# Two layers of graph attention: transposes three steps behind the scores, side work laid anew

### Which function is being tuned?

```python
def attention_0(h, adj):                 # layer 0
    q, k, v = heads(h @ Wq + bq), heads(h @ Wk + bk), heads(h @ Wv + bv)
    s = einsum('bhqd,bhkd->bhqk', q, k) / sqrt(32) + beta * adj
    s = where(adj > 0, s, -9e15)
    return merge(einsum('bhqk,bhkd->bhqd', softmax(s), v))

def attention_1(h, adj):                 # layer 1, bias = adj + adj
    q, k, v = heads(h @ Wq.T), heads(h @ Wk.T), heads(h @ Wv.T + bv)
    s = einsum('bqhd,bkhd->bhqk', q, k) * 384 ** -0.5 + 2 * adj
    s = where(any(s != 0, axis=-1), s, -inf)
    return merge(einsum('bhqk,bkhd->bqhd', nan_to_num(softmax(s)), v)) @ Wo.T + bo

x = x + attention_0(relu(layernorm(x)), adj)
x = x + attention_1(relu(layernorm(x)), adj)
```

### What was edited?

Transposes come three steps behind the scores and not two, VectorE's copies four and not three, both now set per layer. The weighings come one step later, and the copy of their result too. `WAYS` says for each of the 16 tiles of a group who turns it: in layer 0 ScalarE now copies 7 of 12 and VectorE 5 (before 8 and 4); layer 1 stays at 9 and 3, in another order. The side tasks get other steps and banks, and most run all nine matmuls in one step. GpSimd's bias and row-bias work has other steps. No instruction's work is changed.

```diff
--- before.py
+++ after.py
@@ -48,25 +48,26 @@
 T_BANKS, M_BANKS = 2, 3
 
 
-BIAS_STEPS = (4, 20, 28, 36)
-ROW_BIAS_STEPS = ((22, 23, 24, 25), (15, 17, 21, 25))
-LAG_TURN = 2
-LAG_DVE_COPY = 3
+BIAS_STEPS = (1, 18, 21, 31)
+ROW_BIAS_STEPS = ((16, 18, 20, 31), (18, 21, 24, 31))
+
+LAG_TURN = (3, 3)
+LAG_DVE_COPY = (4, 4)
 LAG_TOTAL = T + 3
 
 
 
-LAG_WEIGH = (19, 21, 23, 25)
-LAG_COPY, LAG_OUT, LAG_NORM = 26, 29, 31
-
-
+LAG_WEIGH = (20, 22, 24, 26)
+LAG_COPY, LAG_OUT, LAG_NORM = 27, 29, 31
+
+
+
+
+WAYS = ("ssssadaaddadadaa", "ssssadadaadaaaaa")
 
 
 def turner(layer, n):
-    m = n % GT - T
-    if m < 0:
-        return "squares"
-    return "act" if (m % 3 != 2 if layer == 0 else m % 4 != 3) else "dve"
+    return {"s": "squares", "a": "act", "d": "dve"}[WAYS[layer][n % GT]]
 
 
 TURNED = {way: [[n for n in range(STEPS) if turner(layer, n) == way] for layer in range(2)]
@@ -135,49 +136,49 @@
         tasks.append((steps, kind, k, off, bank))
 
     if layer == 0:
-        add("qk", 3, 0, 0, 0, (3, 3, 3))
-        add("value", 2, 0, 1, 3, (3, 2, 2, 2))
-        add("value", 3, 0, 0, 10, (3, 3, 3))
+        add("qk", 3, 0, 2, 0, (9,))
+        add("value", 2, 0, 1, 3, (9,))
+        add("value", 3, 0, 1, 5, (9,))
         add("turn_out", 2, -1, 1, 13, (1,))
-        add("qk", 4, 0, 2, 14, (3, 3, 3))
-        add("qk", 5, 0, 0, 17, (4, 5))
-        add("turn_h", 0, 1, 1, 19, (1,))
-        add("turn_h", 1, 1, 0, 21, (1,))
-        add("turn_h", 2, 1, 1, 23, (1,))
-        add("turn_h", 3, 1, 0, 25, (1,))
-        add("qk", 0, 1, 0, 28, (5, 0, 4))
+        add("qk", 4, 0, 0, 14, (2, 3, 2, 2))
+        add("qk", 5, 0, 2, 18, (2, 3, 4))
+        add("turn_h", 0, 1, 1, 21, (1,))
+        add("turn_h", 1, 1, 0, 22, (1,))
+        add("turn_h", 2, 1, 2, 23, (1,))
+        add("turn_h", 3, 1, 1, 24, (1,))
+        add("value", 0, 1, 1, 27, (9,))
+        add("turn_out", 0, 0, 0, 29, (1,))
+        add("qk", 0, 1, 2, 30, (9,))
+        add("qk", 1, 1, 0, 32, (9,))
+        add("value", 1, 1, 1, 35, (9,))
+        add("qk", 2, 1, 0, 44, (3, 0, 3, 3))
+        add("turn_out", 1, 0, 1, 45, (1,))
+    else:
+        add("qk", 3, 0, 0, 3, (9,))
+        add("value", 0, 0, 1, 6, (9,))
+        add("value", 1, 0, 2, 7, (9,))
+        add("value", 2, 0, 0, 8, (9,))
+        add("value", 3, 0, 0, 10, (9,))
+        add("turn_out", 2, -1, 0, 13, (1,))
+        add("qk", 4, 0, 1, 14, (9,))
+        add("turn_a", 0, -1, 2, 16, (1,))
+        add("qk", 5, 0, 0, 19, (9,))
+        add("turn_a", 1, -1, 1, 19, (1,))
+        add("turn_a", 2, -1, 0, 22, (1,))
+        add("project", 0, -1, 2, 22, (9,))
+        add("turn_h", 0, 1, 1, 23, (1,))
+        add("turn_a", 3, -1, 0, 24, (1,))
+        add("turn_h", 1, 1, 2, 24, (1,))
+        add("turn_h", 2, 1, 1, 26, (1,))
+        add("project", 1, -1, 2, 26, (4, 5))
+        add("turn_h", 3, 1, 0, 27, (1,))
         add("turn_out", 0, 0, 1, 29, (1,))
-        add("value", 0, 1, 2, 31, (3, 3, 3))
-        add("qk", 1, 1, 0, 34, (5, 0, 4))
-        add("value", 1, 1, 1, 38, (3, 0, 3, 0, 3))
-        add("qk", 2, 1, 2, 44, (3, 2, 2, 2))
-        add("turn_out", 1, 0, 0, 45, (1,))
-    else:
-        add("qk", 3, 0, 0, 0, (3, 3, 3))
-        add("value", 0, 0, 1, 4, (5, 4))
-        add("value", 1, 0, 0, 6, (5, 0, 4))
-        add("value", 2, 0, 1, 10, (4, 5))
-        add("value", 3, 0, 0, 12, (3, 3, 3))
-        add("turn_out", 2, -1, 2, 13, (1,))
-        add("qk", 4, 0, 1, 15, (5, 0, 4))
-        add("turn_a", 0, -1, 2, 16, (1,))
-        add("qk", 5, 0, 0, 18, (5, 0, 4))
-        add("turn_a", 1, -1, 2, 19, (1,))
-        add("turn_a", 2, -1, 1, 20, (1,))
-        add("turn_a", 3, -1, 2, 22, (1,))
-        add("turn_h", 0, 1, 0, 23, (1,))
-        add("turn_h", 1, 1, 1, 24, (1,))
-        add("turn_h", 2, 1, 0, 26, (1,))
-        add("project", 0, -1, 2, 26, (4, 5))
-        add("turn_h", 3, 1, 1, 28, (1,))
-        add("turn_out", 0, 0, 0, 29, (1,))
-        add("project", 1, -1, 2, 30, (5, 4))
-        add("qk", 0, 1, 0, 32, (4, 5))
-        add("qk", 1, 1, 1, 34, (4, 0, 5))
-        add("project", 2, -1, 0, 38, (5, 0, 4))
-        add("qk", 2, 1, 1, 42, (3, 2, 2, 2))
-        add("turn_out", 1, 0, 0, 45, (1,))
-        add("project", 3, -1, 2, 46, (5, 4))
+        add("qk", 0, 1, 0, 30, (9,))
+        add("qk", 1, 1, 2, 32, (9,))
+        add("project", 2, -1, 0, 35, (9,))
+        add("project", 3, -1, 1, 38, (9,))
+        add("turn_out", 1, 0, 1, 45, (1,))
+        add("qk", 2, 1, 2, 46, (5, 4))
     tasks.sort()
     for bank in range(M_BANKS):
         mine = [steps for steps, _, _, _, b in tasks if b == bank]
@@ -653,7 +654,7 @@
                     for kind, k, of, _ in tasks_at(step + 2, g, 0):
                         if kind == "turn_h":
                             apply_norm(of, k)
-                    at = tile_of(step, g, LAG_TURN)
+                    at = tile_of(step, g, LAG_TURN[layer])
                     if at and at[1] in tiles_of["act"]:
                         of, n = at
                         u, t = n // T, n % T
@@ -835,7 +836,7 @@
                             dve.wait_ge(folded, of.count(2 * H, 2 * u + 2))
                             nc.vector.tensor_reduce(total[:, of.slot(), u, :], halves[:, u % 2, :, 0:N // 8], AX.X,
                                                     ALU.add).then_inc(total_done, 1)
-                    at = tile_of(step, g, LAG_DVE_COPY)
+                    at = tile_of(step, g, LAG_DVE_COPY[layer])
                     if at and at[1] in tiles_of["dve"]:
                         of, n = at
                         u, t = n // T, n % T
```

### What did one profiled run look like?

How to read it: one execution, slowest core, us unless ns; L and a number is a source line. 1 busy time by engine, 2 the same in 40 slices (tenths; PEclk the granted TensorE clock), 3 DMA queues, 4 the chain that set the end, 5 groups by cost and what they waited for, 6 DMA issues and landing times.

```text
span 2453.8 us, 49623 instructions
## 1 busy us (share of the span) xinstructions
PE 2256.4 (92%) x13632; PEld 1539.5 (63%) x13632; DVE 1959.1 (80%) x5048; ACT 1914.7 (78%) x4568; POOL 1480.7 (60%) x1822
## 2 busy tenths in 40 slices
PE   6999999999999999999489999999999999999997
PEld 4566666656666665665366676666666666666665
DVE  4877878777777877777388888888888888888885
ACT  5888888878888887888377778877788787877775
POOL 5334434233443433341188888888888888888886
PEclk9999999999999999999799999999999999999998
DMA  6676787777678777676557686667776677766854
GB/s 188 191 191 192 198 236 196 201 203 186 196 201 236 194 206 199 181 201 190 159 154 192 189 224 178 168 188 215 198 200 158 176 219 194 211 159 176 222 151 132
DMA packets 237918, 469.39 MB, mean 191 GB/s; under 512 B 33872, under 2 KB 86096, under 8 KB 225360
## 3 DMA queue, kind: packets, MB, share of 16 engines
q1 hardware_dynamic: 237648, 466.23, 69.3%
HBM read 189.27 MB, written 125.83 MB: 128 GB/s over the span
## 4 chain that ended last, share of the span: by engine, by line
PE 14%; DVE 9%; POOL 8%; issue 8%; ACT 5%; SPq 4%; DMA 2%; DVEq 0%; ACTq 0%; POOLq 0%
PE m_ps L890 6%; SPq L400 4%; POOL halves L557 4%; POOL halves L552 3%; PE t_ps L995 3%; DVE pt L856 3%; DVE masked L874 2%; ACT probs L675 2%; PE o_ps L948 2%; PE s_ps L979 2%; DMA qk_stack<-qk_parts 1%; ACT pt L663 1%; DMA pt<-squares_dram 1%; DVE pt L845 1%; DVE total L836 1%
## 5 line engine op out<-in xcount | busy, mean ns | idle before, releaser
L675 ACT ACTIVATE probs<-masked,neg_max 128x512 f32<-128x512 f32 x1536 | 1106.6, 721 | 363.0 <-DVE neg_max L874 357.5
L874 DVE CUSTOM_DVE_ANT_0 masked<-s_ps,bias 128x512 f32<-128x512 f32 x1536 | 1032.9, 678 | 255.1 <-PE s_ps L979 238.7
L995 PE MATMUL t_ps<-ident,probs 128*128 128x128 f32 x4608 | 728.6, 281 | 109.8 <-ACT probs L675 95.3
L995 PEld LDWEIGHTS t_ps<-ident,probs 128*128 128x128 f32 x4608 | 533.8, 142 | 440.0 <-ACT probs L675 324.5
L979 PE MATMUL s_ps<-qk_stack 96*128 96x512 f32 x1536 | 667.0, 436 | 17.0 <-DVE neg_max L874 16.0
L552 POOL TENSOR_TENSOR halves<-masked 128x256 f32<-128x256 f32 x768 | 551.0, 736 | 159.7 <-DVE neg_max L874 144.5
L663 ACT ACTIVATE pt<-t_ps 128x512 f32<-128x512 f32 x816 | 481.9, 591 | 72.4 <-PE t_ps L995 65.8
L948 PE MATMUL o_ps<-pt,v_sb 128*32 128x512 f32 x3072 | 407.9, 604 | 17.4 <-DMA pt<-squares_dram 15.5
L557 POOL TENSOR_TENSOR halves<-halves 128x512 f32<-128x512 f32 (+1 forms) x384 | 388.3, 1011 | 30.1
L543 POOL TENSOR_TENSOR x<-x,update 128x512 f32<-128x512 f32 x48 | 61.6, 1284 | 551.9 <-DVE update L814 551.9
L979 PEld LDWEIGHTS s_ps<-qk_stack 96*128 96x128 f32 x1536 | 291.6, 190 | 146.9 <-DVE neg_max L874 72.1
(11 more groups left out here) (77 smaller groups left out, 3067.6 us busy)
## 6 DMA issues: line engine op xcount, KB each, us to landing
qk_stack<-qk_parts SPq DMA_DIRECT2D x1152, 128.0 KB, 3.0
squares_dram<-pt SPq DMA_DIRECT2D x96, 1024.0 KB, 4.4
pt<-squares_dram SPq DMA_DIRECT2D x384, 256.0 KB, 5.6
bias<-in_adj_dram SPq DMA_DIRECT2D x32, 1024.0 KB, 9.4
x_next<-in_x_dram SPq DMA_DIRECT2D x64, 192.0 KB, 6.1
x<-in_x_dram SPq DMA_DIRECT2D x64, 192.0 KB, 3.0
between_dram<-x SPq DMA_DIRECT2D x64, 192.0 KB, 2.1
x_next<-between_dram SPq DMA_DIRECT2D x64, 192.0 KB, 6.3
```

Of the source, the lines that this page charges most:

```text
L675: nc.scalar.activation(probs[:, n % 4, :], masked[:, n % 4, :], ACT.Exp, bias=neg_max[:, g.slot(), u, t:t + 1], scale=-1.0, accum_out=sums ...
L874: nc.vector.tensor_tensor_reduce(out=masked[:, n % 4, :], in0=s_ps[:, n % 2, :], in1=bias[:, g.slot(), t, :], scale=negate, scalar=BIG, op ...
L995: last = nc.tensor.transpose(t_ps[:, m % T_BANKS, c * P:(c + 1) * P], probs[:, n % 4, c * P:(c + 1) * P], ident[:])
```

### How long did it take before?

| what | value |
|---|---|
| median of 3 runs | 2456.72 us |
| the profiled execution's own time | 2455.58 us |
| its span in the profile | 2453.8 us |
| PE, TensorE matmul, busy | 2256.4 us (92%) |
| DVE, VectorE, busy | 1959.1 us (80%) |
| ACT, ScalarE, busy | 1914.7 us (78%) |
| POOL, GpSimd, busy | 1480.7 us (60%) |
| granted TensorE clock, mean | 0.978 of full speed |

### What did the forecast say?

The prediction took a ring of waits through all engines, not TensorE saturation, to hold the kernel: 2456.7 - 53 (layer 0) - 12 (layer 1) + 10 (whole jobs in one step) is about 2402 us, range 2335 to 2475 us.

### What happened to the run time?

The edit saved 7.2% of the run time.

The changed kernel takes 2280.76 us (median; 2279.43 to 2283.82), the kernel before 2457.27 us: a ratio of 0.9284, 95% interval 0.9267 to 0.9302. The profiled execution's span is 2282.0 us (before 2453.8).

The account below looks back on a forecast made before the run.

Parts of the forecast that it names:

- a ring: Scores, masking on VectorE, exponentials on ScalarE, transposes back on TensorE hold the kernel; transposes wait 324.5 us for exponentials over the span.
- The step that failed first: Side work on TensorE: nine matmuls in one step put 2.2 us between two scores, where three put 0.7; 10 us taken back.
- The step that failed second: The gain ends at the next engine: layer 0 at 85% ScalarE saves about 53 us, layer 1, already at 86%, perhaps 12.
- Reading TensorE's share: TensorE's high busy share is not saturation: a matmul lasts 0.40 us, the next starts 0.24 us later, so restarts count latency.
- The strongest rival: Bursts starve VectorE and GpSimd, layer 1 steps 6 to 10: 3 us per graph, 2550 us at worst; chance of slower 0.24.

### Why was the prediction wrong?

**The direction and the wait were right, the size was not.** The forecast was 2402 us, a gain of 2.2%; measured were 2280.8 us, 7.2%, below the range of 2335 to 2475 us. The forecast saw a ring: transposes on TensorE, two steps behind the scores, wait for exponentials and hold up the next scores. Over the span this wait fell from 324.5 us to 80.1 us with the change, and it is 219.5 us with the lags alone put back.

**The main cause is that three parts need one another: the lag, the new table of side work (places, banks, whole jobs), and the new split of the copies.** The later lags alone gave 2432.4 us, all but the lags 2446.5 us, all but the side table 2395.9 us, all but the split 2343.1 us, all together 2280.8 us. The lag saves 28 us with the old table and split and 166 us with the new ones. With the lag alone the transposes' wait for exponentials falls to 148.2 us, but TensorE's matmuls wait 57.4 us for VectorE's copies (before 13.5) and 55.1 us for the banks of scores (before 16.0). The whole change has both small, 10.3 and 17.0 us. In layer 1, over which the chain of work that ended last reaches back, the chain becomes TensorE's own: 45% of the span, before 14%. These views point the way but don't price the parts: with the side table alone put back the waits for exponentials and for banks of scores were longer than with the lag alone (173.6 and 79.0 us) in a kernel that was 36 us faster, and with the split alone put back the chain was 44% TensorE's in one that was 62 us slower than the change.

**The step that failed first: the side work was entered as a cost of 10 us, and the new split with nothing.** It was argued that nine matmuls in one step leave a hole between two scores. On balance they cost no time in the new places: spreading 14 of the 19 whole jobs again cost 48 us, and putting the old table back cost 115 us. Putting the old split back cost 62 us. A job done in one step delivers two steps earlier than one spread over three; in layer 0 this keeps one piece of VectorE's work out of a step in which VectorE has more to do than masking. Spread, it made the stretch from one masking to the next 3.12 us instead of 1.70, and layer 0 took 1.1 us per graph longer. Whole jobs as such are no gain: at the old places they made the kernel 50 us slower than the old parts did (2445.7 against 2395.9 us). Nor does it help to move the old table one step later with the lag: 2428.3 us.

**The step that failed second: where the gain would end.** The forecast let layer 0 stop at a ScalarE 85% busy, a saving of 53 us, and gave layer 1 12 us because VectorE was already 86% busy there and GpSimd 84%. But the shares went up to 88.9% for ScalarE in layer 0 and to 89.5% and 90.3% for VectorE and GpSimd in layer 1, and the savings were 118 and 65 us (16 graphs, 71.6 to 64.2 and 75.8 to 71.7 us each). A share of about 85% was taken for a limit, and no row had shown one. The lag alone gives 67 us in layer 0, near the forecast, and costs 35 us in layer 1, where a gain was forecast.

**Reading TensorE's share.** That its 92% before wasn't saturation was right: the chain then gave TensorE 14% of the span, and TensorE's busy time itself shrank with the same work. Of the 107 us saved in 19 graphs (nine of layer 0, ten of layer 1), 65 us are TensorE's idle time (75.6 to 10.4 us) and 42 us its busy time (1326.9 to 1285.1 us). Nor is its 99% after the change a proven limit: with the old split put back it was 99% busy in layer 1 too (724.3 of 729.4 us), and a graph took 72.9 us and not 71.7. The Trainium skill says in Perfetto Trace Analysis, Identifying the Most-Contended Engine, that the matmul busy share is not a good measure of how close a kernel is to the roofline, and names the share of weight loads, with the matmul work against its peak, in its place. The trace agrees on the busy share: the same 13632 matmuls were busy 2256.4 us before and 2190.2 us after. Weight loads rose from 63% to 68%; no run here shows that theirs is the better measure. As its reason the Trainium skill gives that pipelined matmuls look smaller in a trace; here they look longer, 0.40 us each with the next one 0.24 us later, and the measurement decides.

**The granted clock** is a rival that the forecast didn't name. In nine graphs of layer 0 it was 0.98 of full speed before the change and 1.00 after it. It isn't the cause of the gain: with the lags alone put back it was 1.00 too, and the kernel took 2446.5 us. What the step from 0.98 to 1.00 is worth was not separated from the rest.

**The strongest rival** that the forecast did name was that whole jobs in layer 1, four value jobs and three weighings in steps 6 to 10, starve the others by 3 us per graph. That did happen: worked out from the starts of the maskings (mean of ten graphs), these five steps took 10.4 us after and 6.6 us before. But the other 43 steps took 61.3 us where they had taken 69.4, so the loss in the burst was repaid more than twice; which of those steps repaid it was not separated.

**What stays open:** which of the new places and banks matter in layer 1, where no single step stands out when jobs are spread; why the new split gains in both layers with the new table and only in layer 1 with the old one; and how the lag's parts (transposes, copies, weighing) share its worth, since they were only moved together.

### What carries over to other kernels?

In a schedule of fixed steps over several in-order engines, a longer lag frees one wait, and the time can go to the next queue unless the side work is laid out for the new lag. Measure the parts together: here later lags were worth 28 us alone and 166 us with the new side work and split. Before a job is spread to smooth one engine, look at the step in which its result reaches the next engine and what that one does there. A busy share of 85% is no ceiling when the chain of waits goes round all engines: here ScalarE, VectorE and GpSimd rose to 89 to 90%. A chain that lies on one engine doesn't prove a ceiling either: it was 44% TensorE's in a kernel of 2343.1 us, and re-splitting the copies took that kernel to 2280.8 us.

### What did the runs show of the hardware that was not expected?

Nothing of the hardware itself. But several engines were held near full at once for hundreds of microseconds, at a granted clock of 1.00: in layer 0 ScalarE and VectorE at 89% and TensorE (modelled time) at 99% with DMA at 83%; in layer 1 VectorE and GpSimd at 90%, ScalarE at 83% and TensorE at 99% with DMA at 73%. Single instructions of ScalarE and VectorE didn't get slower by it: an exponential took 720 ns (before 721), masking 678 ns (678).
